# The steps of every layer norm's inverse root moved from GpSimd to VectorE, the later weights split in nine pieces, the last gates computed by halves

### Which function is being tuned?

```python
x = _layernorm(x + L0(x, adj))   # max over 7 relations A_r @ (x W_r), + b
x = _layernorm(x + L1(x, adj))   # two GCN products, BN, leaky ReLU, skip
x = _layernorm(x + L2(x, adj))   # ((1+eps) x + adj @ x) -> 128x256 -> ReLU -> 256x128
x = _layernorm(x + L3(x, adj))   # below
def _layernorm(x, axis=-1, eps=1e-05):
    return (x - mean(x)) / jnp.sqrt(var(x) + eps)
# L3: conv1 (1 tap), conv2 (17 taps) -> x_conv; exp(-dist) @ relu(x w_msg + b) -> x_nmp
    gi = x_in @ w_ih.T + b_ih            # x_in = [x_conv, x_nmp]
    gh = x @ w_hh.T + b_hh
    r = sigmoid(gi_r + gh_r); z = sigmoid(gi_z + gh_z)
    nn_ = tanh(gi_n + r * gh_n)
    return (1.0 - z) * nn_ + z * x
```

### What was edited?

1. All ten layer-norm roots leave GpSimd. VectorE computes them by a bit trick for a first guess and two polynomial steps, nine dependent operations on 128x4 (or 128x2) values, partly with temporaries in the last columns of PSUM banks; `bn_aggr` also writes there. Its steps are entries of their own in VectorE's order, so other work may stand between them. `BY_POWER`, for which the old way would be taken, is empty.
2. The later weights are split in nine pieces; the lo parts of five of them (0, 1, 2, 7, 8) and of the tap sums are made by VectorE from the raw weights, the others by GpSimd as before, and only for those ScalarE still scales the raw weights.
3. Graph 1's gates are computed in two halves of 256 columns, in six PSUM banks, the first half to its end ahead of the second.
4. The orders of the loads and of all four engines are new. GpSimd's order is shown whole, VectorE's and TensorE's from the last layer's end on.

```diff
+BY_POWER = ()
+RSQRT_SEED = 1597463007.0
+ROOT_A1, ROOT_B1, ROOT_A2, ROOT_B2, ROOT = -0.90348227, 1.7067572, -4.24197631, 5.26529555, 13.31228798
...
+TAP = {k: WCOLS["conv2"][0] + k * C for k in (0, 5, 9, 13, 17)}
+PIECES = (("gin1",) + WCOLS["gin1"] + (0,), ("gin2", WCOLS["gin2"][0], WCOLS["conv1"][1], 0),
+          ("msg", WCOLS["msg"][0], WCOLS["se"][1], 1),
+          ("conv2", TAP[0], TAP[5], 2), ("conv2", TAP[5], TAP[9], 2), ("conv2", TAP[9], TAP[13], 2),
+          ("conv2", TAP[13], TAP[17], 2),
+          ("ih", WCOLS["ih_conv"][0], WCOLS["ih_nmp"][1], 1), ("hh",) + WCOLS["hh"] + (1,))
+BY_VECTOR = (0, 1, 2, 7, 8)
+TAP_HALF = TAPS // 2 * C // 2
...
-            b.rstd, b.shift, b.root = ([own(f"{n}{k}", [P, T]) for k in range(4)]
-                                       for n in ("rstd", "shift", "root"))
+            b.rstd, b.shift, b.root, b.minus_mean, b.guess, b.power = (
+                [own(f"{n}{k}", [P, T]) for k in range(4)]
+                for n in ("rstd", "shift", "root", "minus_mean", "guess", "power"))
+            small = [b.bank[k][:, N - 32:] for k in (0, 1, 1, 0)]
+            b.root_psum = [m[:, 0:4 * T] for m in small]
+            b.mean_var = [b.mean_var[k][:] if k in BY_POWER else
+                          m[:, 4 * T:6 * T].rearrange("p (t q) -> p t q", t=T) for k, m in enumerate(small)]
             return b
...
+        RESET, UPDATE, INPUT = range(3)
+        def gate_bank(g, gate, half):
+            first, last = graph[0].bank, graph[1].bank
+            if g < GRAPHS - 1:
+                return (first[1], first[0], first[2])[gate]
+            return ((last[1], first[2]), (last[0], last[3]), (last[2], first[3]))[gate][half]
+        def gates_before(g, half):
+            return 0 if g < GRAPHS - 1 else 1 + half
         NORM_SCALE, NORM_GAIN = (1.0, SX, SX, 2.0), (SX, SX, SX, 1.0)
...
             run([
-                (at_load, 0, 0), (x_load, 0), (edges_load, 0), (edges_load, 1), (consts_load,), (at_load, 0, 1),
-                (at_load, 0, 2), (at_load, 0, 3), (w_rel_load,), (w_gcn_load,), (x_load, 1), (at_load, 1, 0),
-                (rel_b_load,), (a_load, 0), (at_load, 1, 1), (bias_rows_load,), (w_back_load, 0), (a_load, 1),
-                (w_back_load, 1), (w_back_load, 2), (store, 0, 0), (store, 0, 1), (store, 1, 0), (store, 1, 1)])
+                (edges_load, 0), (consts_load,), (edges_load, 1), (x_load, 0), (at_load, 0, 0), (at_load, 0, 2),
+                (at_load, 0, 1), (at_load, 0, 3), (x_load, 1), (w_rel_load,), (a_load, 0), (w_gcn_load,),
+                (bias_rows_load,), (at_load, 1, 0), (a_load, 1), (w_back_load, 1), (at_load, 1, 1), (w_back_load, 0),
+                (w_back_load, 2), (rel_b_load,), (store, 0, 0), (store, 0, 1), (store, 1, 0), (store, 1, 1)])
             sp.wait_ge(s["stored"], 2 * 16 * GRAPHS)
...
-            def norm_root(g, k, some=range(T)):
-                b, t = graph[g], slice(some[0], some[-1] + 1)
-                pool.wait_ge(s[VAR_DONE[k]], norms_before(g, k, some) + 1)
...
-            def root_last(g, half):
-                norm_root(g, 3, range(HT * half, HT * (half + 1)))
+                p.tensor_tensor(b.shift[k][:, t], b.minus_mean[k][:, t], b.rstd[k][:, t], ALU.mult)\
...
-                a, b = WCOLS[PIECES[piece][0]][0], WCOLS[PIECES[piece][1]][1]
-                pool.wait_ge(s["w_back_scaled"], piece + 1)
+                a, b = PIECES[piece][1:3]
+                pool.wait_ge(s["w_back_scaled"], done_before(piece, False) + 1)
                 lo_part(w_lo[:, a:b], w_raw[:, a:b], w_hi[:, a:b]).then_inc(s["w_back_lo_done"], 1)
-            def sums_of_taps():
+            def sums_of_taps(half):
                 a, b = WCOLS["conv2"]
-                taps = w_raw[:, a + C:b].rearrange("p (j e c) -> p j e c", e=2, c=C)
-                pool.wait_ge(s["w_back_scaled"], len(PIECES))
-                nc.gpsimd.tensor_tensor(tap_sums[:].rearrange("p (j c) -> p j c", c=C), taps[:, :, 1], taps[:, :, 0],
+                taps = w_raw[:, a + C:b].rearrange("p (j e c) -> p j e c", e=2, c=C)[:, 4 * half:4 * half + 4]
+                pool.wait_ge(w_back_loaded[2], 16)
+                pool.wait_ge(s["w_back_scaled"], len(PIECES) - len(BY_VECTOR))
+                nc.gpsimd.tensor_tensor(tap_sums[:, half * TAP_HALF:(half + 1) * TAP_HALF]
+                                        .rearrange("p (j c) -> p j c", c=C), taps[:, :, 1], taps[:, :, 0],
                                         ALU.add).then_inc(s["tap_sums_done"], 1)
-            def tap_sums_lo():
-                pool.wait_ge(s["tap_hi_done"], 1)
-                lo_part(w_lo[:, NRAW:], tap_sums[:], w_hi[:, NRAW:]).then_inc(s["w_back_lo_done"], 1)
             def hidden_lo_first(g):
                 b = graph[g]
...
             run([
-                (constants,), (idents,), (vectors,), (x_scaled_last,), (gcn_fold,), (x_lo_last,), (gin_diagonal,),
-                (x_and_bias, 0), (norm_root, 0, 0), (w_gcn_lo,), (weights_lo, 0), (x_and_bias, 1), (norm_root, 1, 0),
-                (norm_root, 0, 1), (weights_lo, 1), (sums_of_taps,), (weights_lo, 2), (hidden_lo_first, 0),
-                (norm_root, 1, 1), (tap_sums_lo,), (norm_root, 0, 2), (hidden_lo_first, 1), (features, 0),
-                (h1_lo, 0), (h1_sum, 0), (h1_sum_lo, 0), (norm_root, 1, 2), (x3T_and_shift, 0), (features, 1),
-                (kernel_lo, 0, 0), (h1_lo, 1), (h1_sum, 1), (kernel_lo, 0, 1), (kernel_lo, 0, 2), (kernel_lo, 0, 3),
-                (x3T_and_shift, 1), (kernel_lo, 1, 0), (h1_sum_lo, 1), (kernel_lo, 1, 1), (kernel_lo, 1, 2),
-                (kernel_lo, 1, 3), (root_last, 0, 0), (root_last, 0, 1), (root_last, 1, 0), (root_last, 1, 1)])
+                (constants,), (idents,), (vectors,), (x_scaled_last,), (x_lo_last,), (gcn_fold,), (x_and_bias, 0),
+                (x_and_bias, 1), (gin_diagonal,), (w_gcn_lo,), (weights_lo, 3), (weights_lo, 4), (weights_lo, 5),
+                (weights_lo, 6), (sums_of_taps, 0), (sums_of_taps, 1), (hidden_lo_first, 0), (hidden_lo_first, 1),
+                (features, 0), (h1_lo, 0), (x3T_and_shift, 0), (h1_sum, 0), (h1_sum_lo, 0), (features, 1),
+                (h1_lo, 1), (h1_sum, 1), (x3T_and_shift, 1), (h1_sum_lo, 1), (kernel_lo, 0, 0), (kernel_lo, 0, 1),
+                (kernel_lo, 0, 2), (kernel_lo, 0, 3), (kernel_lo, 1, 0), (kernel_lo, 1, 1), (kernel_lo, 1, 2),
+                (kernel_lo, 1, 3)])
...
+            def w_back_lo(piece):
+                a, b = PIECES[piece][1:3]
+                dve.wait_ge(s["w_back_hi_done"], piece + 1)
+                lo_from(w_lo[:, a:b], w_raw[:, a:b], w_hi[:, a:b], SW).then_inc(s["w_vector_lo_done"], 1)
+            def tap_sums_lo(half):
+                dve.wait_ge(s["tap_hi_done"], half + 1)
+                lo_from(tap_part(w_lo, half), tap_sums[:, half * TAP_HALF:(half + 1) * TAP_HALF],
+                        tap_part(w_hi, half), 1.0).then_inc(s["tap_lo_done"], 1)
...
-            def norm_shift(g, k, some=range(T)):
-                b, t = graph[g], slice(some[0], some[-1] + 1)
-                dve.wait_ge(s[ROOT_DONE[k]], norms_before(g, k, some) + 1)
-                v.scalar_tensor_tensor(out=b.shift[k][:, t], in0=b.mean_var[k][:, t, 0], scalar=-1.0,
-                                       in1=b.rstd[k][:, t], op0=ALU.mult, op1=ALU.mult).then_inc(s[NORM_DONE[k]], 2)
...
+            def norm_root(g, k, i, half=None):
+                b, t = graph[g], norm_tiles(half)
+                var, first, d, last = (b.root_psum[k][:, n * T:(n + 1) * T][:, t] for n in range(4))
+                y, a = b.guess[k][:, t], b.power[k][:, t]
+                dve.wait_ge(dve_step, norm_at[g, k, half])
+                if i == 0:
+                    ins = v.tensor_scalar(var, b.mean_var[k][:, t, 1], LN_EPS * NORM_SCALE[k] ** 2,
+                                          ROOT / NORM_GAIN[k] ** 2, ALU.add, ALU.mult)
+                elif i == 1:
+                    ins = v.tensor_scalar(y.bitcast(I32), var.bitcast(I32), -0.5, RSQRT_SEED, ALU.mult, ALU.add)
+                elif i == 2:
+                    ins = v.tensor_tensor(first, var, y, ALU.mult)
+                elif i == 3:
+                    ins = v.tensor_tensor(a, first, y, ALU.mult)
+                elif i == 4:
+                    step(v.scalar_tensor_tensor(out=d, in0=a, scalar=ROOT_A1, in1=a, op0=ALU.add, op1=ALU.mult))
+                    ins = v.scalar_tensor_tensor(out=last, in0=a, scalar=ROOT_A2, in1=a, op0=ALU.add, op1=ALU.mult)
+                elif i == 5:
+                    ins = v.scalar_tensor_tensor(out=y, in0=d, scalar=ROOT_B1, in1=y, op0=ALU.add, op1=ALU.mult)
+                elif i == 6:
+                    ins = v.scalar_tensor_tensor(out=b.rstd[k][:, t], in0=last, scalar=ROOT_B2, in1=y, op0=ALU.add,
+                                                 op1=ALU.mult)
+                else:
+                    v.scalar_tensor_tensor(out=b.shift[k][:, t], in0=b.mean_var[k][:, t, 0], scalar=-1.0,
```

(129 more changed lines are left out.)

265 lines of the change are left out of this document (141 added, 124 removed).

### What did one profiled run look like?

One profiled execution on the slowest core, in us unless ns is written; L12 is line 12 of the kernel. 1 busy time (PEld: TensorE's weight loads), 2 busy tenths in 40 slices (PEclk: granted clock), 3 DMA queues, 4 the chain that ended last, 5 costly groups with the idle time before them and its releaser, 6 DMA issues.

```text
span 138.2 us, 2220 instructions; the slowest of 8 cores (135.7 to 138.2 us)
## 1 busy us (share of the span) xinstructions
PE 113.1 (82%) x756; PEld 65.9 (48%) x756; DVE 85.6 (62%) x208; ACT 77.6 (56%) x166; POOL 69.1 (50%) x116
## 2 busy tenths in 40 slices
PE   6978975999979977879745959986999999999330
PEld 2367523564644634435332437873675675454110
DVE  0139984898858779775537561604646175876782
ACT  3349848923626316756547069116988495460822
POOL 7089996000036330644991906873698882302231
PEclk9999997799999999999996899999999999999955
DMA  4899999500000000000000000000000000000022
GB/s 105 163 281 278 308 325 343 193 5 0 5 0 5 0 0 0 0 0 5 0 0 0 0 0 5 0 0 0 0 5 2 0 0 5 0 0 0 0 76 76
DMA packets 4894, 7.55 MB, mean 55 GB/s; under 512 B 370, under 2 KB 2674, under 8 KB 4756
## 3 DMA queue, kind: packets, MB, share of 16 engines
q1 hardware_dynamic: 4884, 7.41, 18.0%
HBM read 6.89 MB, written 0.52 MB: 54 GB/s over the span
## 4 chain that ended last, share of the span: by engine, by line
POOL 31%; PE 29%; DVE 13%; issue 11%; ACT 9%; DMA 3%; SPq 1%; POOLq 1%; DVEq 0%
PE psum L1262 10%; POOL rstd L461 6%; POOL w_lo L370 5%; ACT pair_hi L664 4%; DMA const_sb<-in_consts_dram 3%; POOL pair_lo L370 3%; PE psum L1257 3%; PE psum L1258 3%; DVE shift L964 3%; DVE stats L947 2%; DVE row L992 2%; PE psum L1246 2%; POOL tap_sums L484 2%; PE psum L1248 2%; PE psum L1247 2%
## 5 line engine op out<-in xcount | busy, mean ns | idle before, releaser
L458 POOL TENSOR_SCALAR root<-mean_var 128x4 f32<-128x4 f32 (+1 forms) x10 | 1.9, 193 | 37.3 <-DVE mean_var L957 37.0
L964 DVE SCALAR_TENSOR_TENSOR shift<-mean_var,rstd 128x4 f32<-128x4 f32 (+1 forms) x10 | 4.0, 396 | 13.0 <-POOL rstd L461 13.0
L664 ACT ACTIVATE pair_hi<-row,shift,rstd 128x128 f16<-128x128 f32 x16 | 6.6, 482 | 9.3 <-DVE shift L964 9.3
L1257 PE MATMUL psum<-h_hi,w_hi 128*128 128x256 f16 (+1 forms) x52 | 11.8, 274 | 0.0
L1258 PE MATMUL psum<-h_hi,w_lo 128*128 128x256 f16 (+1 forms) x52 | 11.8, 272 | 0.0
L1252 PE MATMUL psum<-at_hi,pair_hi 128*128 128x512 f16 x24 | 10.0, 417 | 2.1 <-ACT pair_hi L664 1.6
L370 POOL TENSOR_TENSOR a_lo<-a_in,a_hi 128x512 f16<-128x512 f32 x8 | 9.6, 1211 | 3.7 <-ACT a_hi L571 3.7
L370 POOL TENSOR_TENSOR w_lo<-w_raw,w_hi 128x384 f16<-128x384 f32 (+3 forms) x4 | 9.3, 2333 | 2.4 <-ACT w_hi L571 2.4
L1253 PE MATMUL psum<-at_lo,pair_hi 128*128 128x512 f16 x24 | 9.9, 411 | 0.0
L461 POOL TENSOR_TENSOR rstd<-root,minus_half 128x4 f32<-128x4 f32 (+1 forms) x10 | 8.9, 895 | 0.8
L1262 PE MATMUL psum<-at_hi,pair_lo 128*128 128x512 f16 x32 | 9.2, 379 | 0.0
(11 more groups left out here) (248 smaller groups left out, 357.4 us busy)
## 6 DMA issues: line engine op xcount, KB each, us to landing
w_raw<-in_weights_dram SPq DMA_DIRECT2D x1, 1088.0 KB, 15.9
at_in<-in_adjT_dram SPq DMA_DIRECT2D x4, 256.0 KB, 5.3
at_in<-in_adjT_dram SPq DMA_DIRECT2D x2, 512.0 KB, 11.5
a_in<-in_adj_dram SPq DMA_DIRECT2D x2, 512.0 KB, 12.3
w_raw<-in_weights_dram SPq DMA_DIRECT2D x1, 642.0 KB, 14.0
row<-in_x_dram SPq DMA_DIRECT2D x2, 256.0 KB, 6.9
out_dram<-row SPq DMA_DIRECT2D x4, 128.0 KB, 1.8
w_raw<-in_weights_dram SPq DMA_DIRECT2D x1, 448.0 KB, 7.6
```

The lines of the kernel that those rows point to most:

```text
L664: nc.scalar.activation(dst[:, t], src[:, t], ACT.Identity, scale=b.rstd[k][:, t:t + 1], bias=b.shift[k][:, t:t + 1]).then_inc(s[done], 1)
L964: v.scalar_tensor_tensor(out=b.shift[k][:, t], in0=b.mean_var[k][:, t, 0], scalar=-1.0, in1=b.rstd[k][:, t], op0=ALU.mult, op1=ALU.mult).t ...
L1257: nc.tensor.matmul(dst, weights[0], hi, start=start, stop=False)
```

### What were the times without the change?

| what | value |
|---|---|
| time of three runs | 138.88, 139.82, 139.85 us; median 139.82 |
| the profiled execution | 140.03 us, span of the core shown (3) 138.2 us |
| spans of the cores | 135.7 to 138.2 us |
| busy, core 3 | TensorE 113.1 us (82%), VectorE 85.6 (62%), ScalarE 77.6 (56%), GpSimd 69.1 (50%) |
| chain that ended last, shares of the span | GpSimd 31%, TensorE 29%, VectorE 13%, issue 11%, ScalarE 9%, DMA 3% |
| TensorE busy in 64 to 84 us | 13.71 of 20 us |
| TensorE busy in 124 to 138 us | 6.34 of 14 us, granted clock 0.79 |

### What happened to the run time?

The kernel now needs 4.4% less time.

| | before | after |
|---|---|---|
| median of four runs | 139.83 us (138.88 to 140.35) | 133.94 us (132.42 to 134.25) |
| the profiled execution; span of the core shown | 140.03 us; 138.2 us (core 3) | 132.42 us; 130.6 us (core 6) |
| busy: TensorE, VectorE, ScalarE, GpSimd | 113.1, 85.6, 77.6, 69.1 us | 109.8, 101.0, 77.9, 50.1 us |
| TensorE granted clock, mean of a core | 0.932 to 0.954 | 0.966 to 0.988 |

The ratio after to before is 0.9564, with an interval of 0.9475 to 0.9653: 5.9 us, or 4.4%, faster.

What follows compares the result with a forecast made beforehand. The prediction saw TensorE's chain broken at the middle norms and behind the last gates, with GpSimd's queue as the removable cost: 139.8 - 3 + 1 - 0.3 = 137.5, less a little for earlier lo parts: 137.2 us, range 134.4 to 140.3.

Steps and rivals of the forecast that it cites:

- The queue frees 6 us raw: Second and third layers' norms: taking the roots off GpSimd's queue frees 6 us raw between statistics and shifts.
- The new way: A norm from statistics to shift on VectorE: nine small dependent operations, estimated at 1.8 us.
- The other graph fills half of it, 3 us come through: Middle: the other graph's products already fill about half of the 6 us freed, so 3 us are gained.
- VectorE gets 12 to 15 us more; I charge 1 us: Middle: some 80 small operations and about 3.5 us of weight parts load VectorE, already full there; charged 1 us.
- strongest way to the other side: In-order VectorE delivers lo parts late, TensorE waits at every stage, last chains cost over 2 us more: 141.5 us.
- The gates by halves save 1.5 us: End: the last half's gates go straight through, saving about 1.5 us against whole gates.
- 1.5 us are given back at the end: Last update to last shift: two interleaved polynomial chains take about 3 us, the power's way 1.5; 1.5 us lost.
- Loads and start 0.3 us: New order of the loads and GpSimd's shorter start: 0.3 us gained.
- Halved matmuls cost some tenths: End, gates by halves: the halved matmuls cost some tenths of a us.

### Why was the prediction wrong?

The prediction was 137.2 us, with a range of 134.4 to 140.3; the kernel took 133.94 us. The direction was right and the gain was more than twice the forecast, 5.9 us for 2.6.

**The main cause.** The gain comes from the new division of work together with an order that it makes possible, in the stretch where the two graphs' second and third layers overlap. From graph 1's first to its third layer-norm statistics it was 39.3 us on all eight cores and is 34.7 to 34.8 on seven of them: 4.6 us, where the prediction had 2. In the changed kernel graph 1's second-layer work goes ahead of graph 0's normed rows. With that order alone put back, the changed kernel took 138.58 us, 4.6 more. The order isn't a gain by itself: put alone into the kernel before, it made it 4.7 us slower (144.32), since graph 1's statistics were done at 66.66 us but its root then stood behind 7.8 us of GpSimd's weight work and the shift waited 9.65 us. Roots on VectorE and short weight pieces take that queue away. With the three whole weight pieces put back, the changed kernel took 145.55 us, 11.6 more. With the roots put back on GpSimd and the gates whole it took 136.52, 2.6 more, and the stretch above 37.2 to 38.3 us. What the change does is seen on TensorE: busy for 5.03 of the 6 us from 68 to 74, where it was 2.14, and the granted clock of the next 6 us is 1.00 where it was 0.72; a clock that falls there costs 1.2 to 2.6 us by the runs below.

Step by step:

- **The new order of work had no term at all: the step that failed.** It was treated as a carrier of the other parts, and the middle was put at 3 us gained less 1 us for VectorE's load. Putting the old order back cost 4.6 us, beside the other parts; that overlaps with what those are worth, so the costs of taking each part out can't be added up.
- **"The queue frees 6 us raw": right for the second and third layers, and the first was left out.** From the end of statistics to the end of the shift, the four norms of these layers took 4.0, 3.0, 2.1 and 4.2 us and now take 2.2, 1.8, 1.7 and 1.9: 5.7 us freed. The new way was put at 1.8 us and takes that there. But the two norms of the first layer had no queue: they took 1.7 us each and now take 3.7 and 3.6, as one of the nine steps lasts 1.27 and 1.08 us beside a piece of GpSimd and other work stands between the steps.
- **"The other graph fills half of it, 3 us come through": about right for the roots themselves.** With the roots back on GpSimd and the gates whole, the stretch from graph 1's first to its third norm took 37.2 to 38.3 us on the eight cores, 2.5 to 3.6 more than in the changed kernel; whole gates alone left it at 34.7 to 34.8. A part of that comes with the clock (below): with the roots alone put back, the three cores whose clock stayed at 1.00 in the middle took 35.5 us, only 0.8 more. What failed is that this was taken for the whole gain of the middle.
- **"VectorE gets 12 to 15 us more; I charge 1 us": the load was right, and the charge shows in one place.** It went from 85.6 to 101.0 us. With only the roots back on GpSimd the stretch from graph 1's first to its second norm took 18.0 to 18.2 us on the eight cores, against 18.8 on seven of them in the changed kernel, so 0.7 us are paid there. The charge is larger where the order doesn't fit: with the polynomial roots alone in the kernel before, steps waited behind other work in VectorE's list, one norm took 6.4 us instead of 4.0, and the kernel took 143.11 us, 3.4 more. That was the prediction's strongest way to the other side, and the change's order avoids it.
- **"The gates by halves save 1.5 us": right.** With whole gates the changed kernel took 9.5 to 9.9 us from the last gate product to the end, on the eight cores, against 8.1 to 8.6, so 1.2 by the medians; with the roots by the power in both it is 9.2 to 9.5 against 7.7 to 7.9, so 1.5. The whole time doesn't show it clearly: 135.22 us with whole gates, but from 132.42 to 135.88.
- **"1.5 us are given back at the end": too much.** The same stretches price the polynomial: 8.4 us with it and 7.7 with the power (medians of the cores, gates by halves), so 0.7 us are given back. From the start of the last update to the end of the last shift it was 3.4 us and is 3.6. The two halves' chains were put at 17 operations and about 3 us in all; but the first half's statistics are taken before the second half's update ends, and a step of the other half starts 0.07 to 0.13 us after one, so each fills the other's wait. So the end gained 0.8 us (9.2 to 8.4) where the sum had nothing.
- **"Loads and start 0.3 us": open.** Graph 1's first statistics came at 47.4 to 49.9 us on the eight cores before and at 45.4 to 47.9 after. But in the run with the old order put back, which changes nothing before about 56 us, they came at 44.8 to 50.7, so these 2 us aren't shown to be the change's. From these statistics to the end it was 88.3 to 88.5 us on every core and is 82.2 to 83.3, about 5.4 us less; that leaves some 0.5 of the 5.9 to the start. No run changed the loads alone.
- **"Halved matmuls cost some tenths": not seen.** TensorE has 24 more matmuls, and from the third norm to the last gate product it is 39.9 us in both.
- **The clock had no term.** In 74 to 80 us the granted clock was 0.61 to 0.89 on the eight cores before and is 1.00 on all; in 20 to 36 us it was 0.89 on three cores, the slowest among them, and 1.00 on the others, and is 1.00 on all. On the slowest core TensorE's busy time fell by 3.3 us with 24 more matmuls. The clock went with the gaps: with the roots back on GpSimd and the gates whole TensorE was busy for 1.5 to 2.0 of the 4 us from 66 to 70, where it is 2.5 to 3.5 in the changed kernel, and the clock in 68 to 74 us was 0.50 to 0.72 on all eight cores; with whole gates alone, which leave the middle as it is, it stayed at 1.00. What it costs shows between the cores of one run. With the roots alone put back, the stretch from graph 1's second to its third norm (15.9 us in the changed kernel) took 17.5 us on the three cores at 1.00 and 18.8 to 20.1 on the five at 0.50 to 0.72; with the old order of the middle alone put back, it took 15.3 us on the four cores at 1.00 and 16.6 to 17.8 on the four below. So a clock that falls there costs 1.2 to 2.6 us, and the term was missing in the sum.

Left open: how the gain divides between the pieces and the roots, as the runs with pieces also carry the places that I chose for them, what the temporaries in PSUM bring, as no run had them in SBUF in the same order, and whether the order pays with the roots on VectorE alone, without the short pieces.

### What carries over to other kernels?

A change that moves work between in-order engines comes with an order, and the order has to be priced as a term of its own: ask which graph's work may now go first, and what it used to wait for. Test a part both ways; here the order was worth 4.6 us in the new kernel and cost 4.7 us in the old one, and either number alone misleads. Where two streams are interleaved, ask whether the one that lags can go ahead of the rows of the one that leads; here it paid only once its own next wait was short.

### What was unexpected of the hardware?

A VectorE operation with two operands in SBUF, the main on-chip memory, ended, again and again, when GpSimd's running operation ended. The step L1034 is the first to read only `power`, which lies there; it took 0.51 us on average, the next ones 0.16, and at 58.47 us, with GpSimd idle, it took 0.17 itself. The groups of instructions of the changed kernel:

```profile
L1034 DVE SCALAR_TENSOR_TENSOR psum<-power 128x4 f32<-128x4 f32 x7 | 3.6, 509 | 0.2
...
L1035 DVE SCALAR_TENSOR_TENSOR psum<-power 128x4 f32<-128x4 f32 x7 | 1.1, 161 | 0.0
L1037 DVE SCALAR_TENSOR_TENSOR guess<-psum,guess 128x4 f32<-128x4 f32 x7 | 1.1, 158 | 0.2
```

Its costliest call on VectorE's timeline:

```profile
36.78 1.27 DVE L1034 SCALAR_TENSOR_TENSOR psum<-power 128x4 f32<-128x4 f32 x1
37.97 0.16 DVE L1035 SCALAR_TENSOR_TENSOR psum<-power 128x4 f32<-128x4 f32 x1
```

and GpSimd's beside it:

```profile
36.63 1.40 POOL L416 TENSOR_TENSOR w_lo<-w_raw,w_hi 128x640 f16<-128x640 f32 x1 [2.50 <-ACT w_raw L614]
```

The step ends at 38.05 and GpSimd's piece at 38.03. The same pairs of ends are 68.22 and 68.20, and in the kernel before 60.16 for the shift of 2.50 us and 60.15 for a piece of 2.62 us. Steps with one operand in PSUM stayed at 0.16 to 0.17 us beside GpSimd's work, as those at 67.48 and 67.69 beside the tap sums that ended at 68.20. The Trainium skill's page "SBUF — State Buffer", section "Who interferes with whom", says that VectorE and GpSimd share a pair of ports as an exclusive lock, which a VectorE instruction with at most one input in that memory, outside the two-port modes, doesn't ask for; these traces agree.

The size of it was the surprise: with the whole pieces back in the changed kernel, four fp32 scalings that take 1.11 us took 6.10, as they overlapped GpSimd's tap sums (2.66 us for two) and then a piece of 4.30 us; the longest of the four took 4.34. The longest step in the changed kernel was 1.27 us, beside a piece of 1.40: in these traces the length of GpSimd's piece is about the most that one such operation lost to it.
